# 33 of 36 gathered tiles transposed by crossbar DMAs instead of by TensorE

### What does this kernel compute?

```python
def _L0_ffn_ref(x, gate_w, gate_b, w1, b1, w2, b2):      # _L1_ffn_ref is the same
    TOP_K = 2
    flat_x = x.reshape(-1, D)
    raw_weights = softmax(flat_x @ gate_w + gate_b, axis=-1)
    top_w, top_idx = jax.lax.top_k(raw_weights, TOP_K)
    one_hot = jax.nn.one_hot(top_idx, E)
    gate_output = (one_hot * top_w[..., None]).sum(axis=-2)
    h = gelu(einsum('td,edh->teh', flat_x, w1) + b1)      # D = 128, h of 512
    expert_out = einsum('teh,ehd->ted', h, w2) + b2
    return einsum('ted,te->td', expert_out, gate_output)

x = x + _L0_conv_ref(_ln_c(x), ...)
t = _to_tokens(x)
t = t + _L0_ffn_ref(_ln_t(t), ...)
x = _from_tokens(t, x)
x = x + _L1_conv_ref(_ln_c(x), ...)
t = _to_tokens(x)
t = t + _L1_ffn_ref(_ln_t(t), ...)
x = _from_tokens(t, x)
```

### What does the change do?

Tiles 3 to 35 of each layer are transposed by one DMA each, issued on SyncE's queue, straight from the `land` slot into `xt`; tiles 0 to 2 are still turned by TensorE and copied by VectorE. The matmuls of a unit wait for the tile's DMA (`xt_landed`) instead of VectorE's copy. The gates are copied by an instruction of its own (`copy_gates`), which waits for the gather, and a slot is given back to GpSimd when both the transpose has landed and the gates are copied. Seven pairs of semaphores, one for each layer, become single ones with counts that go on in layer 1 (`tvar` stands for them here).

```diff
@@ -51,6 +51,7 @@
 CPB = NCH // NBATCH
 ROWW = C + E
 LAND = 6
+N_TURN = 3
 NCLS = E * (E - 1) // 2
 COL0 = [sum(E - 1 - i for i in range(a)) for a in range(E - 1)]
 UNITS = TOPK * NT + NCLS - 1
@@ -244,13 +245,13 @@
-        tvar = [sem(f"tvar{l}") for l in range(2)]
...
+        tvar = sem("tvar")
...
@@ -267,6 +268,8 @@
         gathered = [sem(f"gathered{s}") for s in range(LAND)]
         xt_ready = [sem(f"xt_ready{l}") for l in range(2)]
         xt_copied = [sem(f"xt_copied{l}") for l in range(2)]
+        xt_landed = [sem(f"xt_landed{s}") for s in range(LAND)]
+        gates_copied = sem("gates_copied")
         h_ready = [sem(f"h_ready{l}") for l in range(2)]
         gelu_ready = [sem(f"gelu_ready{l}") for l in range(2)]
         hhi_ready = [sem(f"hhi_ready{l}") for l in range(2)]
@@ -318,6 +321,12 @@
 
             before = h * (4 + N_PE[0])
             return before + sum(2 if m < N_PE[h] else 1 for m in BN_ORDER[h][:BN_ORDER[h].index(g) + 1])
+
+        def turned_by_dma(l, i):
+
+            per_layer = [sum(1 for k in range(N_TURN, NT) if k % LAND == s) for s in range(LAND)]
+            so_far = sum(1 for k in range(N_TURN, i + 1) if k % LAND == i % LAND)
+            return 16 * (l * per_layer[i % LAND] + so_far)
 
         def tile_of(u):
 
@@ -366,6 +375,15 @@
                 sp.dma_start(routed[l][n * TB * P:(n + 1) * TB * P, :].rearrange("(t p) w -> p t w", p=P),
                              rows[:, n % 2]).then_inc(rows_stored[l][n % 2], 16)
 
+            def turn_rows(l):
+
+                sp.wait_ge(inverse_done, l + 1)
+                sp.wait_ge(unit_done, l + 1)
+                for i in range(N_TURN, NT):
+                    sp.wait_ge(gathered[i % LAND], 16 * (l * (NT // LAND) + i // LAND + 1))
+                    sp.dma_start_transpose(xt[:, i * 2 * P:(i + 1) * 2 * P].rearrange("p (k m) -> p k m", k=2),
+                                           land[:, i % LAND, 0:C].bitcast(F16)).then_inc(xt_landed[i % LAND], 16)
+
             def load_outputs(l):
 
                 sp.wait_ge(scattered, 16 * NT * (l + 1))
@@ -382,12 +400,14 @@
                          t["L1_ffn_w2"].rearrange("e (c p) d -> p e c d", p=P)).then_inc(ld_w[1][1], 16)
             for n in range(NBATCH):
                 store_rows(0, n)
+            turn_rows(0)
             sp.wait_ge(w2_ready[1], W2_PIECES)
             sp.dma_start(slab_d[:, 0:E * F].rearrange("p (e f) -> p e f", e=E),
                          t["L1_ffn_w1"].rearrange("e d f -> d e f")).then_inc(ld_w[1][0], 16)
             load_outputs(0)
             for n in range(NBATCH):
                 store_rows(1, n)
+            turn_rows(1)
             load_outputs(1)
             for b, images in ((0, 2), (2, 2), (4, 2), (6, 1), (7, 1)):
                 sp.wait_ge(out_ready, -(-(b + images) * HW // (GT * P)))
@@ -498,7 +518,11 @@
 
                 def gather(i):
                     if i >= LAND:
-                        pool.wait_ge(xt_copied[l], i - LAND + 1)
+                        if i - LAND < N_TURN:
+                            pool.wait_ge(xt_copied[l], i - LAND + 1)
+                        else:
+                            pool.wait_ge(xt_landed[i % LAND], turned_by_dma(l, i - LAND))
+                        pool.wait_ge(gates_copied, NT * l + i - LAND + 1)
                     pool.indirect_dma_start(land[:, i % LAND, :], None, routed[l],
                                             bass.IndirectOffsetOnAxis(ap=inv[:, i:i + 1], axis=0))\
                         .then_inc(gathered[i % LAND], 16)
@@ -1187,9 +1211,12 @@
 
                 def copy_xt(i):
                     v.wait_ge(xt_ready[l], i + 1)
-                    v.tensor_copy(gates[:, i * E:(i + 1) * E], land[:, i % LAND, C:ROWW])
                     v.tensor_copy(xt[:, i * 2 * P:(i + 1) * 2 * P], bank_xt[i % 2][:].bitcast(F16)[:, 0:2 * P])\
                         .then_inc(xt_copied[l], 1)
+
+                def copy_gates(i):
+                    v.wait_ge(gathered[i % LAND], 16 * (l * (NT // LAND) + i // LAND + 1))
+                    v.tensor_copy(gates[:, i * E:(i + 1) * E], land[:, i % LAND, C:ROWW]).then_inc(gates_copied, 1)
 
                 def low(u):
                     v.wait_ge(hhi_ready[l], u + 1)
@@ -1199,6 +1226,7 @@
                 def add_y(u, g, a):
                     v.wait_ge(y_ready[l], u + 1)
                     v.wait_ge(acc_zero, NT * l + tile_of(u) + 1)
+                    v.wait_ge(gates_copied, NT * l + tile_of(u) + 1)
                     if u > 0:
                         v.wait_ge(acc_done[l], u)
                     at = acc[:, bass.ds(a, P)]
@@ -1206,14 +1234,15 @@
                         op1=ALU.add).then_inc(acc_done[l], 1)
 
                 v.wait_ge(table_ready, 4 * (l + 1))
-                for i in range(3):
+                for i in range(N_TURN):
                     copy_xt(i)
+                    copy_gates(i)
                 low(0)
                 for u in range(UNITS):
                     if u % 4 == 0:
                         g, a = table_values(ENG.DVE, tab_ga, u, (NT - 1) * P, NT * E)
-                    if u % 2 == 0 and u // 2 + 3 < NT:
-                        copy_xt(u // 2 + 3)
+                    if u % 2 == 0 and u // 2 + N_TURN < NT:
+                        copy_gates(u // 2 + N_TURN)
                     if u + 1 < UNITS:
                         low(u + 1)
                     add_y(u, g[u % 4], a[u % 4])
@@ -1514,7 +1543,10 @@
                     pe.lower_ap(xlo)
                     for w in hi + lo:
                         pe.lower_ap(w, for_matmul_weights=True)
-                    pe.wait_ge(xt_copied[l], tile_of(u) + 1)
+                    if tile_of(u) < N_TURN:
+                        pe.wait_ge(xt_copied[l], tile_of(u) + 1)
+                    else:
+                        pe.wait_ge(xt_landed[tile_of(u) % LAND], turned_by_dma(l, tile_of(u)))
                     if u >= 4:
                         pe.wait_ge(gelu_ready[l], u - 3)
                     for c in range(FC):
@@ -1563,8 +1595,6 @@
                 hidden(2)
                 turn(2)
                 for u in range(UNITS):
-                    if u % 2 == 0 and u // 2 + 3 < NT:
-                        turn(u // 2 + 3)
                     if u + 3 < UNITS:
                         if (u + 3) % 4 == 0:
                             units(u + 3)
```

More of the change, by code:

```diff
@@ L246, in metaformer_kernel @@
         tok_ready = [sem(f"tok_ready{l}") for l in range(2)]
-        tvar = [sem(f"tvar{l}") for l in range(2)]
[L248 to L253, removed]
+        tvar = sem("tvar")
+        tstd = sem("tstd")
+        lg_shift = sem("lg_shift")
+        lg_exp = sem("lg_exp")
+        class_ready = sem("class_ready")
+        rank_ready = sem("rank_ready")
+        tok_scale = sem("tok_scale")
         xn_tok = [sem(f"xn_tok{l}") for l in range(2)]
@@ L627, in root @@
             def root(l):
-                sc.wait_ge(tvar[l], 1)
-                nc.scalar.activation(rstd[:], rstd[:], ACT.Sqrt, scale=1.0 / (XS * XS)).then_inc(tstd[l], 1)
+                sc.wait_ge(tvar, l + 1)
+                nc.scalar.activation(rstd[:], rstd[:], ACT.Sqrt, scale=1.0 / (XS * XS)).then_inc(tstd, 1)
             def exps(l):
-                sc.wait_ge(lg_shift[l], 1)
-                nc.scalar.activation(expd, logit, ACT.Exp).then_inc(lg_exp[l], 1)
+                sc.wait_ge(lg_shift, l + 1)
+                nc.scalar.activation(expd, logit, ACT.Exp).then_inc(lg_exp, 1)
             def xn_rows(l, n):
-                sc.wait_ge(tok_scale[l], 1)
+                sc.wait_ge(tok_scale, l + 1)
                 if n >= 2:
@@ L1001, in pick_pairs @@
             def pick_pairs(l):
-                TS(rstd[:], mv[:, :, 1], LN_EPS_T, None, ALU.add).then_inc(tvar[l], 1)
-                v.wait_ge(tstd[l], 1)
+                TS(rstd[:], mv[:, :, 1], LN_EPS_T, None, ALU.add).then_inc(tvar, 1)
+                v.wait_ge(tstd, l + 1)
                 link(v.reciprocal(rstd[:], rstd[:]))
                 link(STT(out=shift[:], in0=mv[:, :, 0], scalar=-1.0, in1=rstd[:], op0=ALU.mult, op1=ALU.mult))
-                TS(shift[:], shift[:], XS, None, ALU.add).then_inc(tok_scale[l], 1)
+                TS(shift[:], shift[:], XS, None, ALU.add).then_inc(tok_scale, 1)
                 link(TT(logit, tok[:, :, C:ROWW], over_e(rstd[:]), ALU.mult))
@@ L1010, in pick_pairs @@
                 link(v.tensor_reduce(top[:], logit, AX.X, ALU.max))
-                TT(logit, logit, over_e(top[:]), ALU.subtract).then_inc(lg_shift[l], 1)
-                v.wait_ge(lg_shift[l], 1)
+                TT(logit, logit, over_e(top[:]), ALU.subtract).then_inc(lg_shift, 1)
+                v.wait_ge(lg_shift, l + 1)
                 link(STT(out=tmp, in0=logit, scalar=0.0, in1=over_t(rev[:]), op0=ALU.is_equal, op1=ALU.mult))
@@ L1024, in pick_pairs @@
                     TT(cls[:, c, :], pair_code[:, c].unsqueeze(2).to_broadcast([P, NCLS // 2, NT]),
```

(12 more changed lines are left out.)

### What does the profiler show before the change?

One profiled execution on the slowest core, in us unless ns is written; L12 is line 12 of the kernel. 1 busy time (PEld: TensorE's weight loads), 2 busy tenths in 40 slices (PEclk: granted clock), 3 DMA queues, 4 the chain that ended last, 5 costly groups with the idle time before them and its releaser, 6 DMA issues.

```text
span 601.8 us, 16646 instructions
## 1 busy us (share of the span) xinstructions
PE 473.5 (79%) x6007; PEld 415.6 (69%) x6007; DVE 443.5 (74%) x1179; ACT 381.6 (63%) x708; POOL 198.1 (33%) x296
## 2 busy tenths in 40 slices
PE   4997993357999999998955696710599999999964
PEld 2576670126999999998634476600499999999963
DVE  3799758994777777777579479699577777776743
ACT  1354777714787878775557566494177777777743
POOL 9200000017445784433310000000554387744330
PEclk9998996557999999998976597955599999999987
DMA  9953231231111110040220000013211111100019
GB/s 177 257 192 81 63 101 40 83 88 43 27 25 35 49 48 29 26 168 19 87 90 1 1 1 0 2 42 109 49 31 25 26 44 47 45 24 24 29 31 306
DMA packets 37665, 38.61 MB, mean 64 GB/s; under 512 B 5350, under 2 KB 28084, under 8 KB 37588
## 3 DMA queue, kind: packets, MB, share of 16 engines
q1 hardware_dynamic: 31796, 27.69, 16.1%
q0 software_dynamic: 5056, 9.76, 5.9%
q10 hardware_dynamic: 736, 0.11, 0.2%
HBM read 23.09 MB, written 12.09 MB: 58 GB/s over the span
## 4 chain that ended last, share of the span: by engine, by line
PE 64%; DVE 24%; ACT 5%; issue 3%; DMA 2%; SPq 0%; POOL 0%; DVEq 0%; POOLq 0%; ACTq 0%
PE bank L1522 9%; PE bank L1523 7%; PE bank L1524 7%; PE bank L1545 7%; PE bank L1541 7%; PE bank L1542 7%; PE bank L1602 3%; PE bank L1445 3%; PE bank L1537 2%; PE bank L1476 2%; DVE slab_b L1120 2%; DVE rows L1043 2%; DVE slab_c L970 2%; PE bank L1402 1%; DVE sums L988 1%
## 5 line engine op out<-in xcount | busy, mean ns | idle before, releaser
L706 ACT ACTIVATE slab_c<-bank 128x512 f32<-128x512 f32 x198 | 118.2, 597 | 100.0 <-PE bank L1524 96.0
L502 POOL DMA_INDIRECT land<-routed,inv x72 | 76.9, 1068 | 285.5 <-DVE inv L1137 231.4
L1522 PE MATMUL bank<-slab_b,w1hi 128*128 x792 | 146.5, 222 | 8.2 <-DVE slab_b L1191 5.5
L1524 PE MATMUL bank<-slab_b,w1lo 128*128 x792 | 146.6, 223 | 0.0
L1523 PE MATMUL bank<-slab_b,w1hi 128*128 x792 | 146.6, 223 | 0.0
L1196 DVE SCALAR_TENSOR_TENSOR slab_c<-slab_c 128x512 f16<-128x512 f32 x198 | 136.0, 687 | 5.4 <-issue 5.1
L713 ACT ACTIVATE slab_c<-slab_c 128x512 f16<-128x512 f32 x198 | 122.8, 621 | 0.0
L1205 DVE SCALAR_TENSOR_TENSOR slab_a<-bank,gates,slab_a 128x128 f32 x198 | 69.2, 349 | 61.7 <-PE bank L1545 60.8
L508 POOL DMA_INDIRECT expert_out<-slab_a,inv x72 | 85.0, 1180 | 87.7 <-DVE slab_a L1205 86.1
L1541 PE MATMUL bank<-w2hi,slab_c 128*128 x792 | 110.4, 220 | 0.0
L1542 PE MATMUL bank<-w2lo,slab_c 128*128 x792 | 110.3, 220 | 0.0
(11 more groups left out here) (267 smaller groups left out, 785.8 us busy)
## 6 DMA issues: line engine op xcount, KB each, us to landing
routed<-rows SPq DMA_DIRECT2D x8, 612.0 KB, 3.6
slab_c<-expert_out SPq DMA_DIRECT2D x8, 576.0 KB, 5.8
slab_b<-in_x_dram SPq DMA_DIRECT2D x8, 288.0 KB, 7.3
slab_a<-in_x_dram SPq DMA_DIRECT2D x4, 576.0 KB, 8.5
slab_d<-slab_c SPq DMA_DIRECT2D x32, 72.0 KB, 2.0
slab_d<-in_L_ffn_w_dram SPq DMA_DIRECT2D x1, 2048.0 KB, 8.4
out_dram<-slab_a SPq DMA_DIRECT2D x3, 576.0 KB, 2.9
land<-routed,inv POOLq DMA_INDIRECT x72, 2.7
```

The costliest lines, as they stand in the source:

```text
L502: pool.indirect_dma_start(land[:, i % LAND, :], None, routed[l], bass.IndirectOffsetOnAxis(ap=inv[:, i:i + 1], axis=0))\
L706: nc.scalar.activation(ring_h[:, u % 3, :], bank_h[u % 4][:], ACT.Gelu, scale=1.0 / (XS * WS_))\
L1522: mm(hv, hi[c], xhi, start=True, stop=False)
L1524: ins = mm(hv, lo[c], xhi, start=False, stop=True)
```

### What were the times without the change?

| what | value |
|---|---|
| time, median of 3 (lowest to highest) | 603.74 us (603.67 to 604.54) |
| span of the profiled execution, first to last instruction | 601.8 us |
| busy, share of the span: PE / DVE / ACT / POOL | 79% / 74% / 63% / 33% |
| chain that ended last, by engine: PE / DVE / ACT | 64% / 24% / 5% |
| granted TensorE clock, mean of the span | 0.874 |
| experts of layer 0 and layer 1, from the first to the last transpose of a gathered tile | from 135.5 us; to 532.6 us |

### What happened to the run time?

The kernel now needs 1.1% less time.

| | before | after |
|---|---|---|
| time, median of 4 (lowest to highest) | 603.70 us (603.47 to 604.54) | 596.55 us (596.00 to 597.84) |
| ratio, 95% interval | | 0.9887 (0.9865 to 0.9909) |
| span of the profiled execution | 601.8 us | 595.2 us |
| TensorE matmuls (transposes among them) / VectorE instructions | 6007 / 1179 | 5875 / 1113 |

The kernel became faster by 7.15 us, 1.1%; 596.8 us was forecast.

A forecast was written before the change was run, and what follows sets the result against it. TensorE was taken to bound the experts: 603.74 us before, minus 7.5 us for transposes taken off TensorE, plus 0.6 us for late tiles, gives 596.8 us, range 594 to 606.

The forecast's parts named there:

- TensorE sets the pace, and a transpose costs its pitch: Experts: TensorE, busy 19.95 of 20 us, is the limit; 66 transpose pairs removed at 0.113 us save 7.5 us.
- VectorE's saved copies give nothing: Experts: VectorE loses 66 PSUM copies, but they end no wait on the limiting path; counted as nothing.
- ScalarE does not become the limit: Experts: ScalarE needs 1.22 us a unit, below TensorE's 1.40, so the 7.5 us come through almost whole.
- 0.3 us a layer is lost to a late tile at the start: Start of each layer: a late tile costs 0.3 us, 0.6 us in all, taken off the gain.
- A tile's DMA fits if it takes the queue less than about 2.8 us: SyncE's queue: a tile is wanted every 2.91 us, gathers run up to six ahead, so DMA latency is hidden.
- The strongest way to the other side: SyncE's queue: slow transposes follow one another, 4.0 us a tile, kernel 676 us; slower as a whole got 0.20.

### Why was the prediction right, and where it was not?

The main cause: in the experts TensorE is the full engine (busy 19.95 of 20 us before the change), and 132 of its instructions, the two transposes of each of 66 tiles, went elsewhere. The experts of the two layers became 3.6 and 3.7 us shorter (154.1 to 150.5 and 150.3 to 146.6 us), out of 603.70 to 596.55 us in all. With 66 spare pairs of transposes put back on TensorE, the tiles still coming by DMA, layer 1's outputs took 143.7 us, as before the change (143.8 us) and not as after it (140.3 us).

- **TensorE sets the pace, and a transpose costs its pitch,** not the 0.22 us of its record. Forecast: 66 pairs at 0.0565 us a matmul give 7.5 us. Right: 7.3 us, and units end 1.40 us apart where 1.51 us stood across a pair. The Trainium skill, "TensorE: Matmul & The Clock Gate", section "Back-to-back issue gap", gives about 81 ns for a 128-column matmul in a sustained stream of weight load and matmul pairs; worked out from it, an estimate, the gain would be 132 x 0.081 = 10.7 us. The trace of the kernel before has 56.5 ns (354 matmuls and 351 weight loads in 20 us at a granted clock of 1.00), and that decides.
- **VectorE's saved copies give nothing.** Right. With 66 copies put back on VectorE alone the kernel took 0.9853 of the time before (0.9815 to 0.9891), with the change alone 0.9887 (0.9865 to 0.9909), and layer 1's outputs took 140.5 against 140.3 us.
- **ScalarE does not become the limit.** Right: 0.597 + 0.622 = 1.22 us a unit against TensorE's 1.40, and it was busy 16.4 of 20 us after the change.
- **0.3 us a layer is lost to a late tile at the start.** Wrong. No engine waited for a transpose anywhere in the trace after the change. What came off the 7.3 us instead was 0.7 us of span outside the experts, 0.5 us of it before the first one, which lies within the spread of kernels with the same code there (138.1 to 140.0 us). That the total of 596.8 us came so near to 596.55 is in part luck: the 0.6 us taken off for a wait that did not occur were about the size of this.
- **A tile's DMA fits if it takes the queue less than about 2.8 us.** The bound held, but the price came from the wrong quantity. A 72 KB copy's 2.0 us from issue to landing stood for the transpose; but landing is hidden, and the queue's own time decides. That was 1.17 us a tile. With each tile transposed twice it was 2.99 us a tile in layer 0, just over the bound; TensorE waited for a landing twice, 0.9 us in all, and the kernel took 597.2 us. With each tile transposed three times it was 4.35 us in layer 0 and 4.23 us in layer 1, and the kernel took 680.0 us with TensorE waiting for landings 42 times, 62.4 us in all.
- **The strongest way to the other side,** transposes that wait for each other, 4.0 us of queue a tile and 676 us, did not occur: with each tile transposed twice, 4.20 us from issue to landing was seen where issues followed each other at 1.29 to 2.4 us. Its price was of the right size but too high: with three DMAs a tile, 4.29 us on average, its sum 603.7 + 66 x (4.29 - 2.91) gives 695 us, and 680 us was measured. How much of the 15 us is the transposes' head start over TensorE was not measured.

### What carries over to other kernels?

To price an instruction taken off a full TensorE, divide a busy stretch by its count of matmuls; a record overlaps with its neighbours, and its duration says four times too much here (0.22 against 0.0565 us). To ask whether a DMA can take the work over, compare the queue's time for each issue, sustained, with the time in which the consumer uses one tile; the landing counts for how far ahead it must be issued and for how long the source's slot stays taken. Work put back alone, engine by engine, tells at once which of several savings was the gain.

### What did the runs show of the hardware?

- A crossbar transpose of 128x256 fp16 (64 KB) held SyncE's queue 1.17 us with one a tile, when issues were spaced, but came to 1.41 to 1.50 us on average with two or three a tile, when they followed one behind the other.
- In the DMA engines it is not cheap. SyncE's DMA queue had 16.1% of 16 engines over 601.8 us before and 20.2% over 595.2 us after: 96.9 and 120.2 us, so 23.3 / 66 = 0.35 us of all 16 engines a tile, some 185 GB/s (an estimate from these shares; with each tile transposed two or three times it comes to 0.36 us a transpose). The Trainium skill, "Advanced Engine Details and Errata", section "X-Bar Transpose (TRN2)", expects 350 to 400 GB/s; the transposes of this trace, 64 KB each and with gathers beside them, came to about half of that.
- With 66 pairs of transposes put back on TensorE, an extra wait of 0.39 us at the start of layer 1 went with a granted clock of 0.52 from 436 to 440 us, close to the lower level of 1.2 GHz, against 0.91 in the kernel before: 23 matmuls fewer, which at 0.0565 us each are 1.3 us, three times the wait itself. That the wait kept the clock low was not tested by itself. In layer 0 the same wait came with the clock already at 1.00, and the start took 0.7 us longer.
